# The local part of a linear attention through f32 column tiles of the values

**Profile.** The page is one execution under the profiler, slowest core; times in us unless marked ns, Lnnn a source line. Parts: engine busy times, 40 slices in busy tenths (PEclk is TensorE's granted clock), DMA queues, the critical chain, the costliest instruction groups (busy, mean ns, idle before and its releaser), DMA issues.

```text
span 275.3 us, 6737 instructions; the slowest of 8 cores (271.1 to 275.3 us)
## 1 busy us (share of the span) xinstructions
PE 233.6 (85%) x2690; PEld 148.8 (54%) x2690; DVE 187.5 (68%) x422; ACT 186.8 (68%) x348; POOL 125.9 (46%) x142
## 2 busy tenths in 40 slices
PE   0699769978897899898976868997798999899896
PEld 0445657867786567554842534534334455454675
DVE  2877598479878946844869999959756136574622
ACT  1689997896856384498377444638779785489850
POOL 8303937896966576688858700000000002355530
PEclk9998995799999599999999965569999999999999
DMA  6991567760000000000457661000000000000012
GB/s 175 245 317 59 136 189 216 231 216 18 2 2 1 7 0 2 5 1 2 129 138 229 194 188 47 3 1 4 2 3 3 3 3 0 2 0 0 2 57 96
DMA packets 14998, 20.17 MB, mean 73 GB/s; under 512 B 2104, under 2 KB 12664, under 8 KB 14968
## 3 DMA queue, kind: packets, MB, share of 16 engines
q1 hardware_dynamic: 13848, 18.70, 23.2%
q10 hardware_dynamic: 1120, 1.05, 1.1%
HBM read 13.32 MB, written 6.29 MB: 71 GB/s over the span
## 4 chain that ended last, share of the span: by engine, by line
PE 33%; ACT 24%; DVE 21%; DMA 6%; POOL 6%; issue 6%; SPq 1%; ACTq 0%; POOLq 0%; DVEq 0%
DVE mxs L1120 10%; PE bank L1267 7%; PE bank L1377 6%; PE bank L1250 4%; ACT place L732 3%; DMA kst<-wall 3%; ACT place L734 3%; PE bank L1209 2%; ACT place L787 2%; PE bank L1448 2%; PE bank L1226 2%; PE bank L1323 2%; POOL place L607 2%; ACT place L756 2%; ACT place L793 2%
## 5 line engine op out<-in xcount | busy, mean ns | idle before, releaser
L1120 DVE TENSOR_REDUCE mxs<-bank 128x2 f32<-128x512 f32 (+6 forms) x70 | 49.5, 760 | 8.8 <-PE bank L1348 8.5
L842 ACT ACTIVATE place<-bank 128x512 f32<-128x512 f32 (+1 forms) x96 | 43.0, 539 | 15.5 <-PE bank L1364 15.2
L584 POOL TENSOR_TENSOR ve<-mv,epsc 128x2 f32<-128x2 f32 x16 | 3.1, 195 | 81.5 <-DVE mv L971 81.3
L645 POOL TENSOR_TENSOR place<-place 128x1024 f16<-128x1024 f32 x16 | 34.6, 2181 | 9.1 <-ACT place L793 9.0
L607 POOL TENSOR_TENSOR place<-place 128x512 f16<-128x512 f32 x22 | 26.0, 1183 | 21.2 <-ACT place L734 21.1
L1267 PE MATMUL bank<-w2q,place 128*128 128x256 f16 x256 | 29.6, 273 | 1.9 <-DVE place L1008 1.7
L1267 PEld LDWEIGHTS bank<-w2q,place 128*128 128x128 f16 x256 | 24.7, 98 | 6.9 <-DVE place L1008 2.7
L1323 PE MATMUL bank<-eyes,mask_keys 64*128 64x64 bf16 (+2 forms) x256 | 19.9, 237 | 8.6 <-ACT eyes L690 2.1
L732 ACT ACTIVATE place<-bank,b1c 128x512 f32<-128x512 f32 x32 | 22.5, 702 | 6.8 <-PE bank L1250 5.8
L1196 PE MATMUL bank<-ident,place 128*128 128x128 f32 x64 | 12.4, 330 | 12.2 <-DVE place L980 11.9
L734 ACT ACTIVATE place<-bank,b1c 128x512 f16<-128x512 f32 x32 | 22.6, 705 | 0.0
(11 more groups left out here) (158 smaller groups left out, 533.4 us busy)
## 6 DMA issues: line engine op xcount, KB each, us to landing
by_row<-place SPq DMA_DIRECT2D x16, 128.0 KB, 4.2
qst<-by_row SPq DMA_DIRECT2D x4, 512.0 KB, 4.4
kst<-by_row SPq DMA_DIRECT2D x8, 256.0 KB, 5.0
by_dim<-place SPq DMA_DIRECT2D x8, 256.0 KB, 2.4
qst<-by_dim SPq DMA_DIRECT2D x8, 192.0 KB, 3.5
kst<-by_dim SPq DMA_DIRECT2D x8, 192.0 KB, 3.8
x<-x SPq DMA_DIRECT2D x4, 256.0 KB, 4.6
f_stage<-w1t SPq DMA_DIRECT2D x1, 1024.0 KB, 9.5
```

What stands on the lines that cost most here:

```text
L645: G.tensor_tensor(Q.alp[:, n % 2, :, :], am[:, n % 2, :, :], Q.ahp[:, n % 2, :, :], ALU.subtract).then_inc(s["al"], 1)
L842: A.activation(Q.pf[2 * (n % PAIR_SLOTS) + r][:, S2_COL[k]:S2_COL[k] + S2_W[k]], bank_of(L2, ("S2", n, k, r))[:, 0:S2_W[k]], ACT.Exp, scal ...
L1120: ins = V.tensor_reduce(maxima[:, n // 2, lo:hi, n % 2, i], scores[:, :, Q_AT[i]:Q_AT[i] + (i + 1) * P], AX, ALU.max)
```

**Timings so far.**

| what | value |
|---|---|
| median of three runs | 277.98 us (276.07 to 278.13) |
| the profiled execution: span of the slowest core | 275.3 us |
| spans of the eight cores | 271.1 to 275.3 us |
| TensorE matmuls busy | 233.6 us, 85% of the span, 2690 of them |
| VectorE / ScalarE / GpSimd busy | 187.5 / 186.8 / 125.9 us |
| TensorE busy from 40 to 88 us | 43.2 of 48 us |
| chain that ended last, by engine | PE 33%, ACT 24%, DVE 21%, DMA 6%, POOL 6%, issue 6% |
| mean granted TensorE clock, the eight cores | 0.922 to 0.946 of full speed |

**Computes.**

```python
x = x + attn_a(layernorm(x)); x = x + ffn(layernorm(x))
x = x + attn_b(layernorm(x)); x = x + ffn(layernorm(x))
# x: 16 sequences of 512 rows and 256 columns, f32; 16 heads of 16; M = 4 memories; FFN 1024 wide, ternary weights

def attn_a(x):                                   # linear attention, the part that is changed
    q, k, v = heads(x @ w_q.T), heads(x @ w_k.T), heads(x @ w_v.T)
    sq, sk = elu(q) + 1, elu(k) + 1
    rel = einsum('bhsd,mhd->mbhs', sq, memory_norms)
    out_m = einsum('bhsd,mhde->mbhse', sq, memories) / clip(rel, 1e-6)
    mem_out = einsum('mbhse,mbh->bhse', out_m, softmax(rel.mean(-1), axis=0))
    kv_cum = cumsum(einsum('bhsd,bhse->bhsde', sk, v), axis=2)
    num = einsum('bhsd,bhsde->bhse', sq, kv_cum)
    den = clip(einsum('bhsd,bhsd->bhs', sq, cumsum(sk, axis=2)), 1e-6)
    g = sigmoid(gate)
    return merge(g * mem_out + (1 - g) * num / den) @ w_o.T
# attn_b: causal softmax attention with rotary positions
```

**Change tried.** The rectified products stay in f32 (`am`), and so do the values (`va`, 17 columns a head and, for the last head, columns up to 32). A new step `local_sums` takes, for each of eight heads, 32 columns of the values as the stationary tile and 128 columns of the rectified products as the moving one, and writes 32 rows of the second products' bank, in place. ScalarE copies these 128x256 sums to SBUF (`lts`), and `outputs` turns them back and adds them by two f32 matmuls against the identity. ScalarE's f16 copy, GpSimd's low half and VectorE's low half of the values are gone. The key transposes of `SK` read the f32 keys instead of two f16 halves (12 in place of 24 for the two sequences), and the states of `ST` take one f32 matmul for three f16 ones (48 for 144). Buffers are laid out anew, and the turns of `ORDER` are drawn anew for all engines. Core of the diff:

```diff
 ORDER: new strings for "pe", "dve", "act", "pool" and "sync"
...
+SK_CHUNKS = [(0, 1), (2,)]
...
 def jobs1(first):
     jobs = [(("T", k), "xl", k + 1) for k in range(KH)]
     jobs += [(("PA", t), "sq", t + 1) for t in range(4)]
-    jobs += [(("V", j), "vl", j + 1) for j in range(2)]
-    jobs += [(("SK", c), "skt", c + 1) for c in range(NT - 1)]
+    jobs += [(("V", j), "vh", j + 1) for j in range(2)]
+    jobs += [(("SK", k), "skt", k + 1) for k in range(len(SK_CHUNKS))]
     jobs += [(("RM",), "mw", 3)]
     jobs += [(("ST", half), "bf", half + 1) for half in range(KH)]
     for n in range(-1, 9):
         if n + 1 < 8:
-            jobs += [(("PR", n + 1, k), "am", n + 2) for k in range(2)]
+            jobs += [(("PR", n + 1, k), ("am", "lts")[k], n + 2) for k in range(2)]
         if 0 <= n < 8:
             jobs += [(("OU", n, r), "t6", n + 1) for r in range(2)]
+        if 0 <= n - 1 < 8:
+            jobs += [(("OT", n - 1), "ol", n)]
         if n == GAMMA_AT and first:
             jobs += [(("GM",), "quant", 1)]
-        if 0 <= n - 1 < 8:
-            jobs += [(("OT", n - 1), "ol", n)]
     return jobs + [(("WO", j), "xres", j + 1) for j in range(2)]
...
-            Q.vp = own("vp", [P, 2, NT, NH, MW], F16)
+            Q.va = own("va", [P, NT, NH * MW + 32 - MW])
...
-            Q.skt = Q.place3[:, 0:(NT - 1) * 2 * P].bitcast(F16).rearrange("p (c a s) -> p c a s", c=NT - 1, a=4)
+            Q.t6 = Q.place2[:, 0:4 * TERMS * P].bitcast(F32).rearrange("p (r t s) -> p r t s", r=2, t=TERMS)
+            rest = Q.place2[:, 4 * TERMS * P:4 * WIDE].bitcast(F32)
+            Q.skt = rest[:, 0:(NT - 1) * KH * P].rearrange("p (c a s) -> p c a s", c=NT - 1, a=KH)
+            Q.lts = rest[:, (NT - 1) * KH * P:(NT - 1) * KH * P + 2 * KH * P].rearrange("p (b r s) -> p b r s", b=2, r=KH)
...
-            Q.alp = Q.place2[:, 0:4 * S].rearrange("p (r k s) -> p r k s", r=2, k=2)
-            Q.ahp = Q.place2[:, 4 * S:8 * S].rearrange("p (r k s) -> p r k s", r=2, k=2)
-            Q.t6 = Q.place3[:, 0:2 * TERMS * P].rearrange("p (r t s) -> p r t s", r=2, t=TERMS)
...
-                for n in range(10):
-                    if n < 8:
-                        yield f"N{n}"
-                        if n >= 2:
-
-                            pool.wait_ge(s["om"], due(L1, "om", 2 * (n - 1)))
-                        pool.wait_ge(s["ah"], due(L1, "ah", n + 1))
-                        G.tensor_tensor(Q.alp[:, n % 2, :, :], am[:, n % 2, :, :], Q.ahp[:, n % 2, :, :],
-                                        ALU.subtract).then_inc(s["al"], 1)
...
+                    if 1 <= n < 9:
+                        yield f"NV{n}"
+                        act.wait_ge(s["lt"], due(L1, "lt", n))
+                        if n >= 3:
+
+                            act.wait_ge(s["om"], due(L1, "om", n - 2))
+                        A.activation(Q.lts[:, (n - 1) % 2, :, :].rearrange("p r s -> p (r s)"),
+                                     bank_of(L1, ("PR", n - 1, 1))[:, 0:KH * P], ACT.Copy).then_inc(s["lts"], 1)
                     if n < 8:
                         yield f"N{n}"
                         act.wait_ge(s["a"], due(L1, "a", 2 * n + 2))
                         if n >= 2:
 
-                            act.wait_ge(s["al"], due(L1, "al", n - 1))
+                            act.wait_ge(s["lt"], due(L1, "lt", n - 1))
                         for lo, hi, products in pair_of(L1, ("PR", n)):
                             ins = A.activation(am[:, n % 2, lo:hi, :], products, ACT.Relu, scale=AS / QS)
                         ins.then_inc(s["am"], 1)
-                        act.wait_ge(s["am"], due(L1, "am", n + 1))
-                        if n >= 2:
-
-                            act.wait_ge(s["om"], due(L1, "om", 2 * (n - 1)))
-                        A.activation(Q.ahp[:, n % 2, :, :], am[:, n % 2, :, :], ACT.Copy).then_inc(s["ah"], 1)
...
-                for j in range(2):
-                    yield f"V{j}"
-                    dve.wait_ge(s["vh"], due(L1, "vh", j + 1))
-                    for c in range(2):
-                        ins = V.scalar_tensor_tensor(
-                            Q.vp[:, 1, 2 * j + c, :, 0:D],
-                            bank_of(L1, ("V", j))[:, c * H:(c + 1) * H].rearrange("p (h d) -> p h d", d=D),
-                            VS / WS, Q.vp[:, 0, 2 * j + c, :, 0:D], ALU.mult, ALU.subtract)
-                    ins.then_inc(s["vl"], 1)
...
-                    pe.wait_ge(s["al"], due(L1, "al", n + 1))
-                    for h in range(HH8):
-                        r, i = divmod(h, QH)
-                        for part, of_v in ((Q.ahp, 0), (Q.ahp, 1), (Q.alp, 0)):
-                            ins = T.matmul(local[r][:, i], part[:, n % 2, r, i * P:(i + 1) * P],
-                                           Q.vp[:, of_v, c, half * HH8 + h, :],
-                                           start=False, stop=(part is Q.alp), skip_group_check=True)
-                        if i == QH - 1:
-                            ins.then_inc(s["om"], 1)
+                    pe.wait_ge(s["lts"], due(L1, "lts", n + 1))
+                    of_own = ident[:, :].rearrange("p (h w) -> p h w", w=32)[:, :, 0:MW]
+                    for r in range(2):
+                        ins = T.matmul(local[r], Q.lts[:, n % 2, r, :], of_own,
+                                       start=False, stop=True, skip_group_check=True)
+                    ins.then_inc(s["om"], 1)
+                def local_sums(n):
+                    half, c = divmod(n, NT)
+                    into = bank_of(L1, ("PR", n, 1))
+                    if n == 0:
+                        pe.wait_ge(s["vh"], due(L1, "vh", 2))
+                    pe.wait_ge(s["am"], due(L1, "am", n + 1))
+                    for r in range(2):
+                        for i in range(QH):
+                            at = (half * HH8 + r * QH + i) * MW
+                            ins = T.matmul(into[32 * i:32 * (i + 1), r * P:(r + 1) * P], Q.va[:, c, at:at + 32],
+                                           Q.am[:, n % 2, r, i * P:(i + 1) * P], start=True, stop=True,
+                                           skip_group_check=True)
+                    ins.then_inc(s["lt"], 1)
 
...
-                for c in range(NT - 1):
-                    yield f"SK{c}"
-                    if c == 0:
-                        pe.wait_ge(s["sl"], due(L1, "sl", 4))
-                        pe.wait_ge(act_const, 1)
-                    into = take(L1, ("SK", c))
-                    cols = slice(c * P, (c + 1) * P)
-                    for n, (part, half) in enumerate(((Q.sth, 0), (Q.stl, 0), (Q.sth, 1), (Q.stl, 1))):
-                        ins = T.transpose(into[:, :].bitcast(F16)[:, n * P:(n + 1) * P], part[:, 2 * half + 1, cols],
-                                          identh[:, :])
+                for k, chunks in enumerate(SK_CHUNKS):
+                    yield f"SK{k}"
+                    if k == 0:
+                        pe.wait_ge(s["sq"], due(L1, "sq", 4))
+                    into = take(L1, ("SK", k))
+                    for a, c in enumerate(chunks):
+                        for half in range(KH):
+                            at = (a * KH + half) * P
+                            ins = T.transpose(into[:, at:at + P], Q.sq[:, 2 * half + 1, c * P:(c + 1) * P], ident[:, :])
                     ins.then_inc(s["sk"], 1)
...
                 for half in range(KH):
                     yield f"ST{half}"
                     if half == 0:
-                        pe.wait_ge(s["vl"], due(L1, "vl", 2))
-                        pe.wait_ge(s["skt"], due(L1, "skt", NT - 1))
+                        pe.wait_ge(s["vh"], due(L1, "vh", 2))
+                        pe.wait_ge(s["skt"], due(L1, "skt", len(SK_CHUNKS)))
                     into = take(L1, ("ST", half))
-
-                    terms = ((0, 0), (1, 0), (0, 1))
                     for c in range(NT - 1):
                         for cc in range(c + 1):
-                            for part, of_v in terms:
-                                for r, dims in enumerate(half_rows):
-                                    heads = half * HH8 + r * QH
-                                    ins = T.matmul(into[dims, c * BLK:(c + 1) * BLK], Q.skt[:, cc, 2 * half + part, dims],
-                                                   Q.vp[:, of_v, cc, heads:heads + QH, :].rearrange("p h w -> p (h w)"),
-                                                   start=(cc == 0 and (part, of_v) == terms[0]),
-                                                   stop=(cc == c and (part, of_v) == terms[-1]), skip_group_check=True)
+                            for r, dims in enumerate(half_rows):
+                                at = (half * HH8 + r * QH) * MW
+                                ins = T.matmul(into[dims, c * BLK:(c + 1) * BLK], Q.skt[:, cc, half, dims],
+                                               Q.va[:, cc, at:at + BLK], start=(cc == 0), stop=(cc == c),
```

(88 more changed lines are left out.)

**Outcome.** The kernel now needs 1.0% more time.

The changed kernel takes 281.56 us (median of 22 runs) against 277.78 us before (22 runs). The ratio is 1.0102, with a 95% interval of 1.0068 to 1.0137: slower by about 1%. The ratio is one of means without the runs in which one half of the chip ran disturbed, and so smaller than that of the two medians. The slowest core is uneven from run to run: in 20 of the 22 runs at least one core took 278.9 us or more, while in the other two no core took over 276.2 us and the kernel took 278.0 and 277.3 us, as before.

A forecast was written before the change was run, and what follows sets the result against it. TensorE was taken to stay the bound, so only its gaps could go: 3 us of gaps and 1.5 us from an earlier start, 278.0 - 4.5 = 273.5 us, range 268 to 279.

The forecast's parts named there:

- TensorE's own work in the local stage: Local turns: ten f32 matmuls at an estimated 0.6 to 0.8 us replace 24 short ones of 0.77 us; TensorE gains nothing.
- the reading of one row: Local turns: eight f32 column-tile matmuls of 256 columns were read as taking 0.64 us, the basis for pricing the new ten.
- later stages should move up unchanged: Stages after the local turns: same length, only starting earlier, so the 4.5 us won stays in the total.
- GpSimd and ScalarE gave up their time: Local turns: 34 us of GpSimd removed; ScalarE drops 16 copies of 1057 ns for 16 evictions of 405 ns, gaining about 10 us.
- The first turns started sooner: Start of the local turns: 1.5 us won, with no copy, low half or residue of the values ahead of them.
- Gaps on TensorE: Stretch from 40 to 88 us: TensorE is idle 4.8 us, of which 3 us were counted as won.
- The states and key transposes: State sums and their transposes: fewer but f32 matmuls, change put at zero.
- The way to slower that was named: Sums in the late-freed products' bank: TensorE waits for ScalarE twice a turn, 0.4 us in 16 turns, 284 us; slower 0.13.

**Why the prediction was wrong.**

The forecast was 273.5 us (268 to 279), from 277.98, a ratio of 0.984; measured were 281.56 us and a ratio of 1.0102. Two steps failed. One took away the gain, the other made the kernel slower than before.

The main cause is TensorE's own work in the local stage (from the first local product to the last turned result), which the prediction put at no change. Eight f32 sums and two f32 add-back matmuls a turn were given 0.6 to 0.8 us against 0.70 to 0.77 us for the 24 f16 matmuls that they replace. They take 1.07 to 1.17 us: over 16 turns 10.38 and 10.31 us of busy time where the old ones had 12.47, 8.2 us more (about 7 us by the starts of the groups). With the add-back alone turned into bf16 matmuls, its busy time fell from 10.38 to 3.80 us and the ratio from 1.0102 to 0.9897, 5.7 us of the kernel. With 16 more f16 matmuls a turn in the kernel before, 6.4 us more of busy time, that kernel's ratio was 1.0118. The step that failed is the reading of one row: eight f32 instructions on 256 columns in 0.64 us were taken for eight matmuls. They are four. The program's loops issue 128 matmuls on their line, 32 of each length, and the page of the kernel before counts 256:
```profile
L1377 PE MATMUL bank<-place,vb 128*32 128x512 f32 (+3 forms) x256 | 21.3, 460 | 0.9 <-DVE mxs L1120 0.7
```
A count from the source beside that count would have shown it before the run.

The second cause is the step "later stages should move up unchanged". They did not: the softmax attention, whose instructions are the same, took 90.6 us for 88.4. Its turns had been drawn anew as well, as the diff says for all engines. With the turns of the kernel before from that stage on, the changed kernel was 3.6 us shorter (ratio 0.9973), and with the new ones from there on the kernel before was 4.4 us longer (1.0158). TensorE waits there for VectorE's row maxima, its clock falls after the thin stretch, and with the new turns more time is spent at the lower level, 27.3 us against 17.7. That the clock is what costs is read from traces and not tested, and in the kernel before about half of the cost of the new late turns lay outside this stage.

So the two share the miss: with the old late turns the new local part is level with the old one, 0.9973, where 0.984 was forecast, and the new late turns add 1.3%. Both are needed to make the kernel slower: with either one undone it is no longer so. With both undone, the add-back in bf16 and without the low part of the sums, it takes 270.3 us, 2.9% less than before. There the ten matmuls of a turn take 0.74 us, within the 0.6 to 0.8 us assumed, and the late stages have their old order; the time lies in the forecast's range, below its 273.5 us.

On that clock the Trainium skill says, under "What's actually happening" in TensorE: Matmul & The Clock Gate, that the default state is throttled and activity releases the throttle. The trace agrees in the order of events: on one core of the changed kernel TensorE was busy 1.88 of 5 us and the clock was 0.70 in the next 5 us; then it was back at 0.99 while TensorE was busy 2.41 of 5 us, and 0.50 in the 5 us after that.

What held: GpSimd and ScalarE gave up their time, 33.7 and 12.3 us by the pages. The first turns started sooner, by 2.5 us where 1.5 was put. Gaps on TensorE closed by about the 3 us counted: from 45 to 90 us it was idle 6.3 us before (core 1) and 3.3 us after (core 5), by these two rows, of before and of after (us, then busy us and count of PE, PEld, DVE, ACT, POOL, granted clock, DMA share, GB/s):
```profile
45.00:90.00 45.00, 38.67 (x792) 32.52 (x789) 35.31 (x100) 33.43 (x50) 36.46 (x28) 0.96 0.27 85
```
```profile
45.00:90.00 45.00, 41.74 (x667) 32.79 (x666) 33.53 (x97) 22.66 (x48) 6.47 (x12) 1.00 0.25 70
```
The states and key transposes, put at zero together, came to that: the states' matmuls are busy 3.5 us on core 5 where the cores of the kernel before show 3.2 to 4.9, the transposes 2.1 us in both.

The way to slower that was named, TensorE held up twice a turn by the bank that is freed late, is a small part at most: TensorE waited 3.3 us in all for ScalarE in the stage (core 5) where 0.4 us in each of 16 turns had been put, its idle time in the stage shrank, and the bf16 add-back, with the same bank and the same waits, is faster than before.

The local stage is thus 3.0 us longer in sum: 8.2 us of work more, 3 us of gaps less, and less time at the low clock, 3.2 us for 13.4. Three cores of the changed kernel with about 10 us of low clock had a stage of 65.8 to 66.1 us and four with none 62.0 to 62.5, so the difference from before is worth an estimated 3 to 4 us. These terms come to 1 to 2 us, and the rest of the 3.0 us is not accounted for. Why the local stage has less low clock than before, and why some cores have it and others not, was not tested. It bears on the time: the three cores with it were the slowest, and the two of 22 runs in which no core took over 276.2 us were no slower than the kernel before.

**What to carry to other kernels.**

Before an f32 matmul is set against several f16 ones, count its instructions in a row of the trace against the loops that issue them, and price the stationary load: where one operand is an identity and the other only has to be turned and added, 16-bit operands may bring back all that the f32 form costs, if the precision allows it. When an edit draws the order of work anew for the whole program, test the order apart from the edit, by putting each order under the other code behind a common cut. In a stage that another engine bounds, look at the granted clock of each core and not at TensorE's busy share alone.

**What the runs showed of the hardware.**

A plain f32 matmul is two matmul instructions and two weight loads in the trace: 128 issued and 256 recorded for the sums, 32 and 64 for the add-back. An f32 transpose by the identity is one (80 issued, 80 recorded). The Trainium skill, under "TensorE Precision Notes" in FP8 and Floating Point Precision, states that true FP32 takes "4 passes through PE array"; the trace shows two instructions for each matmul, and how many passes are in one is not seen in it.

In the add-back most of the time goes with loading the stationary side. One line's view of the add-back on core 5 of the changed kernel (least/median/greatest ns):
```profile
L1293 PEld LDWEIGHTS bank<-ident,place x64: 186/192/192, 40.1 to 95.5; 128*128 128x128 f32 x64
```
and with bf16 on core 7:
```profile
L1296 PEld LDWEIGHTS bank<-identh,place x32: 95/98/100, 40.4 to 90.5; 128*128 128x128 bf16 x32
```
An f32 load of 128 columns takes 192 ns here and one of bf16 98 ns, and there are twice as many. A load is running in 0.52 of the 0.59 us that the f32 add-back of 68 columns holds TensorE in a turn. Loads overlap with matmuls and both operands changed their type in the bf16 kernel, so the load alone was not tested. The Trainium skill's table under "Weight-path perf modes — Fast Weight Load (FWL) and DoubleRow" in TensorE: Matmul & The Clock Gate has the fast load only for inputs other than FP32; the trace agrees, 98 against 192 ns. The loads of 32 f32 columns took 110 ns, and those of 128 f32 columns for a transpose 142 ns.

Over the 64 core traces the softmax attention, where TensorE waits for VectorE, was 0.24 us longer for each us of low granted clock. In the changed kernel's local stage, where TensorE was idle only about 4 of 62 us, it was an estimated 0.35 to 0.4 us (62.2 to 66 us for about 10 us). These are differences between cores and runs, not a test.
